# Sort logits and Q0 emptied by VectorE between two softmaxes, queries ahead of turned probabilities, own keys not waiting for mixing

## The chip, the cores and the metric

One core of a Trainium2 chip. The metric is the device time of one execution in microseconds (us): 1079.39 is the median of 3 runs of the kernel before (1075.55 to 1079.74).

## The reference, cut to what matters

x is 16 batches of 256 tokens of 128 features. Each batch goes through a modulated layer norm, an attention with 16 heads of 64, a gated residual, a second norm and a mixture of 8 experts with a shared expert. Four heads attend locally (buckets of 4 tokens with their neighbours), twelve attend to their own bucket and to one mixed for it by a softmax over sort logits R:

```python
feats = jnp.concatenate([bq.sum(2), bk.sum(2)], axis=-1)
R = jax.nn.relu(jnp.einsum('bud,bdv->buv', feats, W))
R = jax.nn.softmax(R, axis=-1)
bk_r = jnp.einsum('buv,bvtd->butd', R, bk)
bv_r = jnp.einsum('buv,bvtd->butd', R, bv)
bk2 = jnp.concatenate([bk_r, bk], axis=2)
bv2 = jnp.concatenate([bv_r, bv], axis=2)
dots2 = jnp.einsum('buie,buje->buij', bq, bk2) * dh ** (-0.5)
attn2 = jax.nn.softmax(dots2, axis=-1)
sink_out = jnp.einsum('buij,buje->buie', attn2, bv2)
```

## The kernel before, in words

The program is written out by hand for each engine, with semaphores between them. After loading weights and a prologue come "slots", one for each batch b from -1 to 15. A slot is a software pipeline: it attends for batch b ("att"), prepares keys, values and queries of batch b+1 ("prep"), makes the sort matrix R of batch b+2 ("sort") and finishes the second norm and gate logits of batch b-1 ("post"). Slots 0 to 13 have att, prep and sort; slot 14 has no sort, slot 15 only att and post, slot -1 no att. The slots end at about 730 us; then come the choice of tokens by the gate and the expert stage, which the diff does not touch.

Each engine runs its own list in order. TensorE writes PSUM banks: three that ScalarE empties in turn (open_a waits until the use three before has been emptied), two that VectorE empties in turn (open_v, counted by vec_evac; the order of uses is S0 to S7, R, Q0 to Q3, out), two for turned probabilities (ptbank) and one for probabilities times values, which the second norm's transposes and the gate logits share (pvbank).

TensorE in a slot (L1638): transposes of the next xT (L1410), scores of 8 head pairs (L1550 local, L1553 sorted) with mixing (mix, L1483) and bucket features (L1430) between them, the bucket transposes (L1418), then a wait until mix5 has been emptied (L1672), own_keys for pairs 0 to 2 (project, L1450, three matmuls each) and sorted_keys (L1509), the sort logits R (L1441), own keys 3 to 5, queries Q0, sorted keys, Q1, local keys, and then turned probabilities (prob_turn: local ones L1572, sorted ones L1574) with Q2 and Q3 between the first ones, probabilities times values (L1590), values (L1518, L1521), second_turn (L1608), local values (L1493), gate_logits (L1611 to L1619), r_turn (L1471) and the output projection (L1599).

VectorE in a slot (L750): it empties the scores (L648, L651) and compacts them (L655); soft_start (L663) takes maxima and subtracts them; soft_finish (L676) sums, inverts and multiplies for the sorted scores (Sc; L678, L680, L682) and then for the local ones (Lx; L685, L687, L689, which lets prob_turn 0 go); r_start (L621) empties R (L624), takes its maximum (L627) and subtracts it (L629); queries_out copies Q0 to Q3 from PSUM (L695); then r_finish, the norms, the bias and, when the output is there, the residual (L708, L711).

ScalarE (L1234): evictions of the mixes, features and keys (evac, L1116), the two exponentials of the softmaxes (L1184), that of R (r_exponent, L1145), the local keys, the turned probabilities (prob_turned, L1199) in this order, then values, second norm, local values, gate_logits (L1211), in_order (L1131, L1132) and r_turned (L1155).

GpSimd makes the six spread probability tensors Pe of a slot (L478, 128x512 each) as soon as L682 is done. SP stores the second norm's rows when gate_logits has copied them (lg_evac).

prob_turn alternates between two banks and opens one when its last use but one has been emptied:

```python
before = HP * b + u - 1
if not isinstance(before, int) or before > 0:
    pe.wait_ge(pt_evac, before)
o = ptbank[u % 2]
```

Of the kernel before, what the change touches and what calls it, by code (L numbers as in the profile page):

```python
# [15 lines left out]
NB, NT, D = 16, 256, 128  # L16
# [3 lines left out]
HP, LP, SP_ = H // 2, LH // 2, SH // 2  # L20
# [68 lines left out]
def adaln_sinkhorn_moe(nc, x_d, wq_d, wkv_d, wout_d, bout_d, sortw_d, gatew_d, w1_d, b1_d, w2_d, b2_d,  # L89
                       ws1_d, bs1_d, ws2_d, bs2_d, c_d, wmod_d, out_d):  # L90
    ctx = ExitStack()
    with ctx:
# [456 lines left out]
        def _(dve):  # L549
# [68 lines left out]
                dve.wait_ge(hT_ready, n + 1)  # L618
                v.tensor_tensor(hT_lo, hT_in, hT_hi.bitcast(F32), ALU.subtract).then_inc(hlo_ready, 1)

            def r_start(n, use, bk):  # L621

                dve.wait_ge(vec_full, use + 1)
                v.tensor_scalar(Rx[:].rearrange("p h v -> p (h v)"), bk[:, 0:SP_ * NU], 0.0, None,  # L624
                                ALU.max).then_inc(vec_evac, 1)
                dve.wait_ge(vec_evac, use + 1)
                v.tensor_reduce(r_max[:, :], Rx[:], AX, ALU.max).then_inc(r_step, 1)  # L627
                dve.wait_ge(r_step, 3 * n + 1)
                v.tensor_tensor(Rx[:], Rx[:], r_max[:, :, None].to_broadcast([P, SP_, NU]), ALU.subtract).then_inc(r_sub, 1)  # L629
# [43 lines left out]
                v.tensor_tensor(l_flat, l_flat, l_max[:, :, None].to_broadcast([P, NL, WIN]),  # L673
                                ALU.subtract).then_inc(l_sub, 1)

            def soft_finish(b):  # L676
                dve.wait_ge(s_exp, b + 1)
                v.tensor_reduce(sc_sum[:, :], sc_flat, AX, ALU.add).then_inc(s_step, 1)  # L678
                dve.wait_ge(s_step, 3 * b + 2)
                v.reciprocal(sc_inv[:, :], sc_sum[:, :]).then_inc(s_step, 1)  # L680
                dve.wait_ge(s_step, 3 * b + 3)
                v.tensor_tensor(sc_flat, sc_flat, sc_inv[:, :, None].to_broadcast([P, NS, 2 * W]),  # L682
                                ALU.mult).then_inc(s_prob, 1)
                dve.wait_ge(l_exp, b + 1)
                v.tensor_reduce(l_sum[:, :], l_flat, AX, ALU.add).then_inc(l_step, 1)  # L685
                dve.wait_ge(l_step, 3 * b + 2)
                v.reciprocal(l_inv[:, :], l_sum[:, :]).then_inc(l_step, 1)  # L687
                dve.wait_ge(l_step, 3 * b + 3)
                v.tensor_tensor(l_flat, l_flat, l_inv[:, :, None].to_broadcast([P, NL, WIN]),  # L689
                                ALU.mult).then_inc(l_ready, 1)  # L690
# [50 lines left out]

            dve.wait_ge(w_ld, 32)
            v.tensor_copy(w_hi, w_all[:, 0:2 * HD]).then_inc(split_step, 1)
            r_start(0, 0, vbank[0])
            r_finish(0)
            dve.wait_ge(split_step, 1)
            v.tensor_tensor(w_lo, w_all[:, 0:2 * HD], w_hi.bitcast(F32), ALU.subtract).then_inc(split_step, 1)
# [2 lines left out]
            def slot(b):  # L750
                att, prep, sort, norm, post = slot_kinds(b)
                n, m = b + 1, b + 2
                av, vu = a_uses(prep, sort), v_uses(att, prep, sort)
                offset = v_parity(b)

                def use(name):
                    return v_base(b) + vu[name], vbank[(offset + vu[name]) % 2]

                def bucket_sums():
                    dve.wait_ge(act_evac, a_base(b) + av["xT"] + 1)  # L760
                    hidden_sum(m)

                if att:
                    for w in range(PAIRS):
                        scores_out(b, w, (use(f"S{2 * w}"), use(f"S{2 * w + 1}")))
                        if w == 0 and sort:
                            bucket_sums()
                    soft_start(b, v_base(b) + vu["S1"] + 1)
                    soft_finish(b)
                    if not prep:  # L770

                        dve.wait_ge(s_prob, b + 1)
                        dve.wait_ge(pt_full, HP * b)
                        for j in range(EARLY, SP_):
                            v.tensor_tensor(*spread_of(j), ALU.mult).then_inc(rest_ready, 1)
                elif sort:
                    bucket_sums()
                    first_norm([2, 3], 2 * LN1)
                if sort:
                    r_start(m, *use("R"))  # L780
                if prep:
                    for k in range(HP // 2):
                        queries_out(k, *use(f"Q{k}"))
                if sort:
                    r_finish(m)
                if norm:

                    dve.wait_ge(act_full, a_base(b) + av["xT"] + 1)
                    xhat(m + 1)
                if post:  # L790
                    second_norm(b - 1)
                if att:
                    bias(b)
                    residual(b, *use("out"))
                if sort:
                    low_part(m)
# [298 lines left out]
        def _(act):  # L1095
# [115 lines left out]
            def gate_logits(m):  # L1211
                act.wait_ge(lg_full, m + 1)
                a.copy(logits[:, bass.ds(m * TPB, TPB), :], pvbank[:, 0:TPB * E].rearrange("p (t e) -> p t e", t=TPB))

                act.wait_ge(row_st, 16 * (m + 1))
                a.copy(h2_row[:, :, :], pvbank[:, NT:2 * NT].rearrange("p (t d) -> p t d", t=TPB)).then_inc(lg_evac, 1)
# [16 lines left out]

            def slot(b):  # L1234
                att, prep, sort, _, post = slot_kinds(b)
                m = b + 2
                au = a_uses(prep, sort)

                def use(name):
                    return a_base(b) + au[name], abank[au[name] % 3]  # L1240

                if sort:
                    turn(m, *use("xT"))
                if prep:
                    mixed(use, range(4))
                if sort:
                    features(use)
                if prep:
                    mixed(use, (4, 5))
                if sort:  # L1250
                    buckets_out(use)
                if prep:
                    keys(use, range(3))
                if att:
                    exponents(b)
                if prep:
                    keys(use, range(3, SP_))
                if sort:
                    r_exponent(m)
                if prep:  # L1260
                    local_keys(use)
                if att:
                    pv = (pvbank, vbank[(v_parity(b) + v_uses(att, prep, sort)["out"]) % 2])
                    for u in range(HP):
                        prob_turned(b, u)
                        if u % 2 == 1 and u >= 5:
                            heads_out(b, u // 2 - 2, pv[(u // 2 - 2) % 2])
                    for k in range(PAIRS - 2, PAIRS):
                        heads_out(b, k, pv[k % 2])
                if prep:  # L1270
                    values(use)
                if post:

                    second_norm(b - 1)
                if prep:
                    local_values(use)
                if post:
                    gate_logits(b - 1)
                if sort:
                    in_order(m, a_base(b) + au["VL1"] + 1)  # L1280
                    r_turned(use)

            slot(-1)
            for b in range(0, FIRST_LOOP):
# [93 lines left out]
        def _(pe):  # L1378
# [259 lines left out]
            def slot(b):  # L1638
# [8 lines left out]
                def vuse(name):  # L1647
                    return v_base(b) + vu[name], vbank[(offset + vu[name]) % 2]
# [18 lines left out]
                if prep:  # L1667

                    if not att:
                        pe.wait_ge(split_step, 2)  # L1670
                    pe.wait_ge(hlo_ready, n + 1)
                    pe.wait_ge(act_evac, a_base(b) + au["mix5"] + 1)  # L1672
                    for j in range(3):
                        own_keys(j, use)
                    for j in range(3):
                        sorted_keys(j, use)
                if sort:
                    sorting(a_base(b) + au["feat1"] + 1, *vuse("R"))
                if prep:
                    for j in range(3, SP_):  # L1680
                        own_keys(j, use)
                    queries(0, *vuse("Q0"))
                    for j in range(3, SP_):
                        sorted_keys(j, use)
                    queries(1, *vuse("Q1"))
                    local_keys(use)
                if att:
                    prob_turn(b, 0)
                if prep:
                    queries(2, *vuse("Q2"))  # L1690
                if att:
                    prob_turn(b, 1)
                if prep:
                    queries(3, *vuse("Q3"))
                if att:

                    pv = (pvbank, vuse("out")[1])
                    for u in (2, 3):
# [20 lines left out]
                    second_turn(b - 1, 4 * b + 3)  # L1719
                if prep:  # L1720
                    local_values(use)
                if post:
                    gate_logits(b - 1)
                if sort:
                    r_turn(m, use)
                if att and prep:
                    output(b, *vuse("out"))
                if post:

                    pe.wait_ge(lg_evac, b)  # L1730

            slot(-1)

# [5 lines left out]
                slot(b)  # L1739
            for b in range(AFTER_LOOP, NB):  # L1740
                slot(b)
            second_turn(NB - 1, 4 * NB)
            gate_logits(NB - 1)

# [208 lines left out]
```

## Time and profile before

| what | value |
|---|---|
| median of 3 runs | 1079.39 us |
| profiled execution, its own time | 1077.95 us |
| its span, first to last instruction | 1076.2 us |
| mean granted TensorE clock over the span | 0.946 |
| busy: TensorE, VectorE, ScalarE, GpSimd | 901.2, 676.5, 577.2, 327.9 us |

In the rows further down, a row of a timeline gives the start in us from the span's start, the busy time in us, the engine (PE is TensorE, DVE VectorE, ACT ScalarE, POOL GpSimd), the line, the operation, the output and inputs, the count of merged instructions, and in brackets the idle time of the engine ahead of it with what ended it. PEclk is the granted clock as a share of full speed.

### The profile page before, as it was taken

The numbers are of one execution on the slowest core, as the hardware profiler recorded it, in microseconds if no ns is written. First come the engines' busy times: TensorE is split into PE (matmuls) and PEld (weight loads), VectorE is DVE, ScalarE is ACT, GpSimd is POOL, SyncE is SP. The second block draws the span as 40 slices with busy tenths as digits, with TensorE's granted clock in tenths as the row PEclk, the third lists the DMA queues.
The fourth block names the chain that finished last, engine by engine and source line by source line (L and its number), as shares of the span: only waits on it lengthen the run. The fifth ranks groups of instructions, "written<-read, shape, count | busy, mean of one in ns | idle before, by whom it ended". The sixth has DMA issues, their size and how long they took to land.

```text
span 1076.2 us, 32922 instructions
## 1 busy us (share of the span) xinstructions
PE 901.2 (84%) x11827; PEld 781.9 (73%) x11828; DVE 676.5 (63%) x2000; ACT 577.2 (54%) x1286; POOL 327.9 (30%) x282
## 2 busy tenths in 40 slices
PE   4889999999899999998998999856968887887750
PEld 3668878778788787786787877846868776886750
DVE  6673864955847649559467485475766665655626
ACT  3566665666566666665666665423535544454430
POOL 2320202202202112022022020200017777777771
PEclk8899999999999999999999999977989999899995
DMA  9400000000000000000000000204002322233238
GB/s 292 141 2 3 2 6 5 0 5 4 1 5 0 5 5 0 5 5 0 5 0 5 5 3 6 94 10 116 2 12 37 41 40 40 35 41 41 40 38 236
DMA packets 52994, 35.84 MB, mean 33 GB/s; under 512 B 8836, under 2 KB 48832, under 8 KB 52816
## 3 DMA queue, kind: packets, MB, share of 16 engines
q1 hardware_dynamic: 38304, 23.89, 7.4%
q0 software_dynamic: 12800, 9.83, 6.8%
q10 hardware_dynamic: 1840, 1.44, 0.5%
q8 instruction: 33, 0.54, 0.2%
q14 instruction: 17, 0.14, 0.0%
HBM read 21.69 MB, written 13.46 MB: 33 GB/s over the span
## 4 chain that ended last, share of the span: by engine, by line
PE 52%; DVE 24%; issue 11%; DMA 6%; DVEq 4%; ACT 2%; SPq 1%; POOL 0%; POOLq 0%
PE bank L1521 7%; PE bank L1590 6%; PE bank L1599 5%; PE bank L1553 5%; PE bank L1574 4%; DMA ffn_sum<-Pe,scatter_at 4%; PE bank L1483 4%; PE bank L1450 3%; PE bank L1493 3%; DVE Mt L651 3%; DVE Sc L655 2%; DVEq L976 2%; PE bank L1883 2%; PE bank L1894 2%; PE bank L1430 2%
## 5 line engine op out<-in xcount | busy, mean ns | idle before, releaser
L1116 ACT COPY mixed_kv<-bank 128x512 f32<-128x512 f32 x288 | 202.8, 769 | 114.1 <-PE bank L1509 50.5
L478 POOL TENSOR_TENSOR Pe<-smask,Sc 128x512 f32<-128x512 f32 x92 | 107.1, 1196 | 374.7 <-DVE Sc L682 374.7
L1450 PE MATMUL bank<-split 128*128 128x256 f32 x768 | 112.8, 293 | 26.9 <-ACT mixed_kv L1116 10.8
L524 POOL DMA_INDIRECT ffn_sum<-Pe,scatter_at x72 | 119.2, 1656 | 34.8 <-issue 14.5
L1450 PEld LDWEIGHTS bank<-split 128*128 128x128 f32 x768 | 97.1, 191 | 43.1 <-DVE Rx L624 15.5
L708 DVE TENSOR_TENSOR x<-bank,gates 128x256 f32<-128x256 f32 x16 | 6.8, 425 | 188.2 <-PE bank L1599 188.2
L1337 ACT ACTIVATE mixed_kv<-bank,biasT 128x128 f32<-128x128 f32 x288 | 82.5, 369 | 53.2 <-PE bank L1883 53.0
L655 DVE TENSOR_REDUCE Sc<-Mt 128x32 f32<-128x512 f32 x96 | 99.6, 1080 | 0.0
L514 POOL DMA_INDIRECT Pe<-ffn_rows,gather_at x72 | 72.5, 1006 | 87.0 <-DVE gather_at L985 65.4
L1521 PE MATMUL bank<-w_all,mixed_kv 128*64 128x64 f32 x1536 | 92.3, 222 | 0.0
L1518 PE MATMUL bank<-w_all,hT 128*64 128x512 f32 (+1 forms) x256 | 90.1, 487 | 0.0
L1521 PEld LDWEIGHTS bank<-w_all,mixed_kv 128*64 128x64 f32 x1536 | 89.6, 138 | 0.0
L1883 PE MATMUL bank<-mixed_kv 128*128 128x128 f32 x576 | 86.2, 298 | 0.0
L1894 PE MATMUL bank<-q_area,mixed_kv 128*128 x576 | 82.9, 289 | 0.5 <-ACT mixed_kv L1337 0.5
L1883 PEld LDWEIGHTS bank<-mixed_kv 128*128 128x128 f32 x576 | 78.2, 211 | 0.7
L1894 PEld LDWEIGHTS bank<-q_area,mixed_kv 128*128 128x128 f32 x576 | 74.7, 202 | 3.4 <-issue 0.7
L980 DVE TENSOR_SCALAR mixed_kv<-w 128x512 f32 x72 | 32.2, 447 | 64.9 <-issue 50.1
L651 DVE TENSOR_TENSOR Mt<-bank,smask 128x512 f32<-128x512 f32 x96 | 61.7, 685 | 14.7 <-PE bank L1553 13.9
L1553 PEld LDWEIGHTS bank<-mixed_kv,q_area 64*64 64x64 f32 x1536 | 42.9, 134 | 37.2 <-issue 37.2
L483 POOL COPY h2T<-h2c 128x256 f32 (+1 forms) x16 | 6.4, 398 | 208.6 <-ACT h2c L1208 208.6
L1331 ACT COPY mixed_kv<-bank 128x128 f32<-128x128 f32 x72 | 20.0, 278 | 80.1 <-PE bank L1876 80.0
L1483 PE MATMUL bank<-RT,hb 64*128 64x512 f32 (+1 forms) x256 | 56.2, 536 | 6.9 <-ACT feats L1116 3.2
(255 smaller groups left out, 1875.6 us busy)
## 6 DMA issues: line engine op xcount, KB each, us to landing
ffn_sum<-Pe SPq DMA_DIRECT2D x2, 2112.0 KB, 18.2
gates<-gate_rows SPq DMA_DIRECT2D x1, 2048.0 KB, 9.6
ffn_rows<-h_row SPq DMA_DIRECT2D x16, 128.0 KB, 1.9
w<-in_L_ffn_W_dram SPq DMA_DIRECT2D x1, 2048.0 KB, 8.1
h2T<-ffn_sum SPq DMA_DIRECT2D x4, 512.0 KB, 5.9
w<-ffn_sum SPq DMA_DIRECT2D x4, 512.0 KB, 6.0
out_dram<-x SPq DMA_DIRECT2D x4, 512.0 KB, 3.2
x<-in_L_attn_x_dram SPq DMA_DIRECT2D x2, 768.0 KB, 9.3
```

The source lines that it names most:

```text
L478: nc.gpsimd.tensor_tensor(*spread_of(j), ALU.mult).then_inc(p_ready, 1)
L524: nc.gpsimd.indirect_dma_start(sums_d[k % 2], bass.IndirectOffsetOnAxis(ap=scatter_at[:, k:k + 1], axis=0), y[k], None, compute_op=ALU.add ...
L651: v.tensor_tensor(Mt[:, s, :], bk[:, :], smask[:, :], ALU.mult).then_inc(vec_evac, 1)
L655: v.tensor_reduce(Sc[:, 2 * (w - 1) + s, :, :].rearrange("p g (s j) -> p (g s) j", j=W), Mt[:, s, :].rearrange("p (x u j) -> p x j u", x=2 ...
L1116: a.copy(out, in_).then_inc(act_evac, 1)
L1450: last = t_.matmul(out, lhsT=w_[:, col:col + P], rhs=of_tokens(h_), start=(k == 0), stop=(k == len(parts) - 1))
L1483: last = t_.matmul(o[s][:, at], lhsT=hb[rows, T * P:(T + 1) * P], rhs=sorts[rows, cols], start=True, stop=True)
L1518: last = t_.matmul(o[own:own + GQ, at:at + (h1 - h0) * DH], lhsT=hT[:, W + GQ * g:W + GQ * (g + 1)], rhs=w_all[:, col + h0 * DH:col + h1 * ...
L1521: last = t_.matmul(o[srt:srt + GQ, at + (j - h0) * DH:at + (j - h0 + 1) * DH], lhsT=hm[:, j, GQ * g:GQ * (g + 1)], rhs=w_all[:, col + j * ...
L1553: last[s] = t_.matmul(o[s][c * GQ:(c + 1) * GQ, at * KEYS:(at + 1) * KEYS], lhsT=q, rhs=K2[rows, u - LP, g * KEYS:(g + 1) * KEYS], start=T ...
L1883: last = t_.matmul(bank[k % 2][:, c * P:(c + 1) * P], lhsT=w1_now[k % 3][:, c * P:(c + 1) * P], rhs=rows_T[k % 2], start=True, stop=True)
L1894: last = t_.matmul(bank[2 + k % 2][:, 0:D], lhsT=hid[k % 2][:, c, :], rhs=w2[:, bass.ds(e, 1), c, :].rearrange("p o d -> p (o d)"), start= ...
```

## The change

Five edits. (1) r_start is split: r_positive (L624's operation) empties R ahead of soft_finish, the rest stays behind it. (2) In slots with att, Q0 is copied inside soft_finish, between the sorted and the local softmax, and Q1 ahead of what is left of r_start. (3) TensorE makes Q2 ahead of prob_turn 0 and Q3 ahead of prob_turn 1. (4) TensorE's wait for mix5 moves from ahead of own_keys 0 to 2 to behind them. (5) gate_logits moves behind r_turn and the output projection on TensorE and behind in_order and r_turned on ScalarE; the wait for its eviction at the end of each slot is dropped, with one left after the last slot.

```diff
-            def r_start(n, use, bk):
+            def r_positive(use, bk):
 
                 dve.wait_ge(vec_full, use + 1)
                 v.tensor_scalar(Rx[:].rearrange("p h v -> p (h v)"), bk[:, 0:SP_ * NU], 0.0, None,
                                 ALU.max).then_inc(vec_evac, 1)
+
+            def r_start(n, use):
+
                 dve.wait_ge(vec_evac, use + 1)
...
-            def soft_finish(b):
+            def soft_finish(b, meanwhile):
...
                                 ALU.mult).then_inc(s_prob, 1)
+                meanwhile()
                 dve.wait_ge(l_exp, b + 1)
...
                     soft_start(b, v_base(b) + vu["S1"] + 1)
-                    soft_finish(b)
+                    if sort:
+                        r_positive(*use("R"))
+                    soft_finish(b, lambda: queries_out(0, *use("Q0")) if prep else None)
...
                 elif sort:
                     bucket_sums()
                     first_norm([2, 3], 2 * LN1)
+                    r_positive(*use("R"))
+                if prep:
+                    for k in range(1 if att else 0, 2):
+                        queries_out(k, *use(f"Q{k}"))
                 if sort:
-                    r_start(m, *use("R"))
+                    r_start(m, use("R")[0])
                 if prep:
-                    for k in range(HP // 2):
+                    for k in range(2, HP // 2):
                         queries_out(k, *use(f"Q{k}"))
...
# ScalarE
-                if post:
-                    gate_logits(b - 1)
                 if sort:
                     in_order(m, a_base(b) + au["VL1"] + 1)
                     r_turned(use)
+                if post:
+                    gate_logits(b - 1)
...
# TensorE
                     pe.wait_ge(hlo_ready, n + 1)
-                    pe.wait_ge(act_evac, a_base(b) + au["mix5"] + 1)
                     for j in range(3):
                         own_keys(j, use)
+                    pe.wait_ge(act_evac, a_base(b) + au["mix5"] + 1)
                     for j in range(3):
                         sorted_keys(j, use)
...
                     local_keys(use)
+                if prep:
+                    queries(2, *vuse("Q2"))
                 if att:
                     prob_turn(b, 0)
                 if prep:
-                    queries(2, *vuse("Q2"))
+                    queries(3, *vuse("Q3"))
                 if att:
                     prob_turn(b, 1)
-                if prep:
-                    queries(3, *vuse("Q3"))
-                if att:
...
                 if prep:
                     local_values(use)
-                if post:
-                    gate_logits(b - 1)
                 if sort:
                     r_turn(m, use)
                 if att and prep:
                     output(b, *vuse("out"))
                 if post:
-
-                    pe.wait_ge(lg_evac, b)
+                    gate_logits(b - 1)
...
+            pe.wait_ge(lg_evac, NB - 1)
             second_turn(NB - 1, 4 * NB)
             gate_logits(NB - 1)
```

## Rows read from the trace of the kernel before

**Rows 1.** Busy time of each engine in two stretches; behind the engines PEclk, DMA share, GB/s.

```profile
100.00:680.00 580.00, 541.48 (x8330) 455.75 (x8331) 384.07 (x832) 362.33 (x632) 102.66 (x97) 1.00 0.01 4
382.00:399.00 17.00, 17.00 (x277) 15.99 (x276) 4.82 (x24) 11.47 (x23) 0.40 (x1) 1.00 0.03 8
```

**Rows 2.** Timeline of TensorE, the middle of one slot.

```profile
367.72 1.33 PE L1450 MATMUL bank<-split 128*128 128x256 f32 x9 [0.78 <-ACT mixed_kv L1116]
...
375.24 1.69 PE L1450 MATMUL bank<-split 128*128 128x256 f32 x12 [0.62 <-DVE Rx L624]
...
377.73 0.98 PE L1450 MATMUL bank<-split 128*128 128x256 f32 x6 [0.36 <-DVE q_area L695]
...
379.71 1.03 PE L1574 MATMUL bank<-ident,Pe 128*128 128x128 f32 x8
```

**Rows 3.** Timeline of TensorE, the end of that slot and the next scores.

```profile
394.28 0.51 PE L1614 MATMUL bank<-gwT,h2c 128*128 128x8 f32 x4
...
394.90 0.82 PE L1471 MATMUL bank<-ident,Rd 128*128 128x128 f32 x6
...
399.13 0.38 PE L1410 MATMUL bank<-ident,xh 128*128 128x128 f32 x2
399.90 0.31 PE L1550 MATMUL bank<-KL,q_area 64*64 64x72 f32 x5 [0.39 <-DVE x L708]
```

**Rows 4.** Timeline of VectorE in the same slot.

```profile
371.13 0.75 DVE L673 TENSOR_TENSOR Lx<-Lx,l_max 128x576 f32<-128x576 f32 x1
371.81 0.34 DVE L678 TENSOR_REDUCE sc_sum<-Sc 128x24 f32<-128x192 f32 x1
...
372.52 0.36 DVE L682 TENSOR_TENSOR Sc<-Sc,sc_inv 128x192 f32<-128x192 f32 x1
372.80 0.75 DVE L685 TENSOR_REDUCE l_sum<-Lx 128x8 f32<-128x576 f32 x1
...
373.81 0.90 DVE L689 TENSOR_TENSOR Lx<-Lx,l_inv 128x576 f32<-128x576 f32 x1
374.64 0.55 DVE L624 TENSOR_SCALAR Rx<-bank 128x384 f32<-128x384 f32 x1
...
375.81 1.27 DVE L629 TENSOR_TENSOR Rx<-Rx,r_max 128x384 f32<-128x384 f32 x1
377.00 1.27 DVE L695 COPY q_area<-bank 128x512 f32<-128x512 f32 x2
```

**Rows 5.** Timeline of ScalarE in the same slot.

```profile
377.11 0.52 ACT L1145 ACTIVATE Rx<-Rx 128x384 f32<-128x384 f32 x1 [1.74 <-DVE Rx L629]
...
378.00 0.58 ACT L1199 COPY PT<-bank 72x512 f32<-72x512 f32 x1
```

**Rows 6.** Timeline of GpSimd, its first, second and fourth product; then L629's durations (min/median/max, ns).

```profile
373.05 1.06 POOL L478 TENSOR_TENSOR Pe<-smask,Sc 128x512 f32<-128x512 f32 x1 [21.66 <-DVE Sc L682]
...
374.06 1.57 POOL L478 TENSOR_TENSOR Pe<-smask,Sc 128x512 f32<-128x512 f32 x1
...
376.62 1.37 POOL L478 TENSOR_TENSOR Pe<-smask,Sc 128x512 f32<-128x512 f32 x1
...
L629 DVE TENSOR_TENSOR Rx<-Rx,r_max x16: 557/1266/1269, 20.9 to 632.1; 128x384 f32<-128x384 f32 x16
```

**Rows 7.** Timeline of TensorE in slot 14, the first turned probabilities.

```profile
673.78 0.63 PE L1572 MATMUL bank<-ident,Lx 128*72 128x128 f32 x4 [0.68 <-DVE Lx L689]
```

**Rows 8.** TensorE's timeline and stretches (as rows 1): prologue, expert stage, last slot.

```profile
37.42 0.55 PE L1450 MATMUL bank<-split 128*128 128x256 f32 x1 [1.86 <-ACT hb L1116]
37.50:40.50 3.00, 3.00 (x13) 2.42 (x15) 0.97 (x5) 0.00 (x0) 0.56 (x3) 0.50 0.30 86
...
1015.16 0.33 PE L1876 MATMUL bank<-ident,Pe 128*128 128x128 f32 x1 [1.77 <-DMA Pe<-ffn_rows,gather_at]
1015.20:1018.00 2.80, 2.48 (x20) 2.29 (x21) 2.62 (x12) 1.41 (x5) 2.23 (x2) 1.00 0.37 48
...
715.35 1.66 PE L1574 MATMUL bank<-ident,Pe 128*128 128x128 f32 x8
```

More of the change, by code:

```diff
@@ L743, in _ @@
             v.tensor_copy(w_hi, w_all[:, 0:2 * HD]).then_inc(split_step, 1)
-            r_start(0, 0, vbank[0])
+            r_positive(0, vbank[0])
+            r_start(0, 0)
             r_finish(0)
```

## The prediction

> **What bounds the kernel now.** I read the page's engine shares first and then went by stretch. [rows 1]: from 100 to 680 us TensorE is busy 541 of 580 us at a granted clock of 1.00 (2.4 GHz), VectorE 384, ScalarE 362. So the sixteen slots are TensorE's, and only its waits there can be won. The second half of a slot has none: 382 to 399 us is 17.00 of 17.00. The first half has three that the change speaks of [rows 2]: 0.78 us ahead of the own keys (ScalarE's mix5), 0.62 us ahead of Q1 (VectorE has not emptied R), 0.36 us ahead of Q2 (Q0 not emptied). The waits are counted to the modelled end of the matmul before, and back-to-back rows overlap by about 0.16 us, so filling one is worth that much more. A fourth, 0.39 us, lies at the slot's end behind the output [rows 3]. VectorE's row of operations [rows 4] shows why Q1 and Q2 wait: the softmax, the r_max and the subtraction of L629 stand ahead of the copies.
>
> All times below are those of the slot from 357 us on; 14 slots (0 to 13) have this form.
>
> **End of the slot.** gate_logits costs TensorE 394.28 to 394.90 = 0.62 us [rows 3]. It goes behind the output, so the output ends and VectorE's residual starts 0.62 us sooner. The scores started 0.77 us after the transposes of xT were begun (399.13 to 399.90), waiting for the residual. Now VectorE would let them go at 399.90 - 0.62 = 399.28, while TensorE does gate_logits up to 399.13 and then two transposes, 0.38 us less 0.13 of overlap: 399.38. Gain 0.52 us. It comes after slots 1 to 13; after slot 14, which has no xT, the whole 0.62: 13 x 0.52 + 0.62 = **-7.4 us**. On ScalarE, gate_logits moves past in_order and r_turned and now stands ahead of the next xT eviction, two short copies; behind that eviction ScalarE waits for TensorE's mixes anyway, which covers them. r_turn is 0.62 us earlier; r_finish, for which it waits, stands right behind the copies of Q on VectorE [rows 4], some ten microseconds ahead. SP's store of the rows waits for the same copies and goes some 4 us later; a slot of 42 us covers it. The wait for lg_evac at the end of a slot had been met long before: nothing.
>
> **Own keys.** j=0 needs mix4's bank only, evicted one copy sooner; j=1 still waits for mix5's bank. So 3 of 9 matmuls (1.33 us) run ahead: 0.44 us. Filled waits together: 0.44 + 0.78 + 0.52 = 1.74 us, and TensorE would be ready for the third turning of probabilities (L1574), which started at 379.71, at 377.97.
>
> **What that turning waits for instead.** It needs the bank of the first one, which ScalarE empties, and ScalarE's queue is unchanged: exponent of R, local keys, then that copy [rows 5]: the exponent at 377.11, the copy at 378.00 to 378.58. The exponent waits for L629 on VectorE. The change takes L624 out from ahead of L627, but puts the copies of Q0 and Q1 ahead of it. So I lay VectorE's row anew. L624 at 371.81; L678 at 372.28; L682 at 372.99; Q0's copy at 373.27 (0.61 us to the next, half of the pair's 1.27); L685 at 373.88; L689 at 374.89 (the 1.01 us from L685 as before). That copy doesn't wait: TensorE's sorted keys, which follow Q0, ended at 374.62 (375.24 less the wait of 0.62), 12 matmuls of about 0.12 us put Q0's end at 373.2, and it now comes 0.44 sooner.
>
> Here GpSimd comes in. Its six products start 0.17 us after L682 ends: now 373.52 instead of 373.05. [rows 6]: a product takes 1.06 us, but the second took 1.57 and the fourth 1.37, and these are the ones that met L689 and L629. Both of these read two tensors in SBUF. L689 took 0.90 where L673, the same shape, takes 0.75 before the products begin; L629 took 1.27 in the slots and 0.56 where there is no product (its shortest). L629 ended 0.42 us after the third product did, L689 0.60 us after the first: each waits for the product to end, and the next product for it. Laid anew, the second product runs from 374.53 to 375.59 and L689 issues inside it, 0.36 us after its start: it ends at 375.59 + 0.60 = 376.19 (before: 374.71). Q1's copy at 376.11, L627 at 376.72, L629 at 377.31; the fourth product begins at 377.08, so L629 ends at 378.14 + 0.42 = 378.56, against 377.08. Bounds for that shift of 1.48: 0.24 if neither meets a product (0.75 and 0.56 us), 1.09 if each is held as long as in the rows of before, 2.5 if L629 loses to one more product. I take 1.48, as the median of L629, 1.27, says that the slots repeat the pattern.
>
> The Trainium skill ("SBUF — State Buffer", two separate sides) says that a VectorE operation with two SBUF inputs and a GpSimd operation that reads SBUF exclude each other, and that the loser is held for the whole of the other's instruction. By it the shift is 1.48; by the holds read off the old rows, unchanged, 1.09; the trace agrees with it in L629's 1.27 against 0.56.
>
> Then ScalarE: exponent 378.59, the copy 0.89 later, 379.48 to 380.06, and the third turning starts at 380.1, the fourth (one copy later) in step: **+0.42 us** a slot, x 14 = +5.9 us. In slot 14, without R, the first turning waits already for L689 [rows 7]; this moves back by one copy and its hold, about 1.0 us, of which 0.4 is covered by Q1 and Q2 being done sooner: +0.6 us. The prologue slot waits on loads and masks: nothing. So far the sum is -7.4 + 5.9 + 0.6 = -0.9 us.
>
> **The clock.** The three short waits become one of 380.1 - 378.2 (end of the second turning) = 1.9 us. [rows 8]: in the prologue a wait of 1.86 us, with TensorE busy on both sides, was followed by a granted clock of 0.50 (1.2 GHz), from 37.5 to 40.5 us at the least. A wait of 1.77 us in the expert stage was not: 1.00 behind it. 1.9 us is at that edge. A fall would lie on the turnings and weighted values, which nothing covers. Eight transposes of L1574 took 1.66 us at 0.50 and 1.03 in the slot [rows 2, 8], a ratio of 1.6; with some 3.4 us at the lower level 2.1 us of work are done and 1.3 lost. Between no slot (lower end) and all 14 (+18.2) I take half, since the wait is at the edge: 7 x 1.3 = **+9.1 us**.
>
> The Trainium skill ("TensorE: Matmul & The Clock Gate", the closing table of advice) asks only that gaps between bursts of matmuls stay below a length that this wait does not reach; by it no slot falls and the sum would be 1077.0. The prologue's fall speaks against it.
>
> **Sum.** The profiled execution took 1077.95 us (span 1076.2 and 1.75 around it), 1.4 below the median of 1079.39: 1077.95 - 0.9 + 9.1 = 1086.2, say **1086**.
>
> **Rivals.**
> - No or few falls (0 to 4 slots): 1077 to 1082.3, no change. For it: a wait of 1.77 us left the clock alone, and mine need be only 0.15 us shorter. Against: 1.86 us did not.
> - Faster: L689 keeps its short hold. Its place is the moment at which it issues against the second product's start; more than 0.36 us sooner, or at the product's very end, and it gets the port at once. With 1.09 the third turning starts at 379.7 as before, the wait is 1.5 us and no fall follows: 1077.95 - 7.4 + 0.6 = 1071. With L629 free as well (0.24) it starts 0.84 us sooner: 14 x 0.84 more, 1059. Against: 0.36 us is more than any spread that these rows show.
> - The change does what its parts say, all waits go and ScalarE's queue is no bar: 14 x 1.74 + 7.4 less, 1046. Against: the exponent stands ahead of the copies in ScalarE's program.
> - Falls in nearly all slots: 1095; L629 losing to a further product (1.0 us more a slot), with them: 1109.
>
> **How the numbers follow.** Forecast (5 to 11 falls) 0.42; few falls 0.28; faster 0.24 (1071: 0.13, 1059: 0.07, 1046: 0.04); nearly all slots 0.04, a further product 0.02. So faster by over 0.5% 0.24, within it 0.28, slower 0.48; 0.5%, 5.4 us, is about what a measurement of this kernel can tell from no change. The likeliest case alone spans 1083.5 to 1091.4. The range leaves out the two fastest cases and the slowest: 1066 to 1095.
>
> **What would show it.** Right: L629 ends near 1.5 us later against the scores and ScalarE's exponent after it; TensorE's waits at L1450 gone (but for a short one ahead of the second own keys) and one of 1.8 to 2.0 us ahead of L1574, released by ScalarE's copy; the clock at 0.50 for some 3.4 us behind it in about half the slots; scores 0.9 us behind the output's end without a wait. Wrong: L689 at 0.75 to 0.90 us, or the granted clock at 1.00 throughout, or L1574 waiting for nothing.

## The result and the profile after

The kernel after takes 1101.68 us (median of 4 runs, 1099.78 to 1104.14), the kernel before beside it 1079.57 (4 runs, 1075.55 to 1084.58). The ratio is 1.0204, 95% interval 1.0156 to 1.0252: slower by 1.6 to 2.5%, 15.7 us above the predicted 1086 and outside the range of 1066 to 1095. The profiled execution of after took 1104.14 us (span 1102.4), 26.2 more than that of before (1077.95).

Line numbers of after: L624 empties R, L693 is the last multiplication of the local softmax (L689 of before), L632 the subtraction from R (L629 of before), L699 a copy of Q, L1156 R's exponent, L1210 a turned probability's copy, L1583 and L1585 the local and sorted turnings (L1572 and L1574 of before), L1601 probabilities times values, L1625 and L1629 gate_logits, L1421 the transposes of xT, L1561 the first scores.

A turning is a transpose of probabilities (prob_turn), the third one the first of the sorted ones; a fall is a stretch in which the granted clock goes to 0.50. First TensorE's timeline in the middle of a slot, which answers to [rows 2]:

```profile
335.11 0.62 PE L1461 MATMUL bank<-split 128*128 128x256 f32 x3
336.04 0.97 PE L1461 MATMUL bank<-split 128*128 128x256 f32 x6 [0.31 <-ACT mixed_kv L1127]
...
342.51 2.42 PE L1461 MATMUL bank<-split 128*128 128x256 f32 x18
344.77 0.60 PE L1583 MATMUL bank<-ident,Lx 128*72 128x128 f32 x4
345.23 0.98 PE L1461 MATMUL bank<-split 128*128 128x256 f32 x6
346.05 0.60 PE L1583 MATMUL bank<-ident,Lx 128*72 128x128 f32 x4
348.49 1.14 PE L1585 MATMUL bank<-ident,Pe 128*128 128x128 f32 x8 [1.84 <-ACT PT L1210]
349.56 1.15 PE L1601 MATMUL bank<-PT,VL 72*64 72x64 f32 x32
350.64 1.09 PE L1585 MATMUL bank<-ident,Pe 128*128 128x128 f32 x8
351.67 1.15 PE L1601 MATMUL bank<-q_area,mixed_kv 128*64 128x64 f32 x32
352.75 0.66 PE L1585 MATMUL bank<-ident,Pe 128*128 128x128 f32 x4
```

Of the three waits of before, 0.31 us of the first is left, ahead of the second own keys; the queries wait for nothing. In their place stands one wait of 1.84 us ahead of the third turning. It is there in all 14 slots, at 1.84 to 1.85 us (1.94 in slots 0 and 13).

Next the same rows one slot earlier, and then the windows view (us, busy time of TensorE, weight load, VectorE, ScalarE and GpSimd with their counts, granted clock, DMA share, GB/s) of that stretch, of the one behind it, and of 100 to 680 us:

```profile
302.70 1.82 PE L1585 MATMUL bank<-ident,Pe 128*128 128x128 f32 x8 [1.84 <-ACT PT L1210]
304.45 1.98 PE L1601 MATMUL bank<-PT,VL 72*64 72x64 f32 x32
306.36 1.97 PE L1585 MATMUL bank<-ident,Pe 128*128 128x128 f32 x8
308.26 1.80 PE L1601 MATMUL bank<-q_area,mixed_kv 128*64 128x64 f32 x32
310.00 1.09 PE L1585 MATMUL bank<-ident,Pe 128*128 128x128 f32 x8
```

```profile
302.90:309.70 6.80, 6.80 (x74) 6.02 (x75) 5.63 (x25) 3.06 (x6) 0.17 (x1) 0.50 0.00 0
309.80:315.00 5.20, 5.20 (x124) 4.97 (x122) 0.00 (x0) 2.97 (x6) 0.00 (x0) 1.00 0.00 0
...
100.00:680.00 580.00, 543.94 (x8059) 458.87 (x8061) 365.69 (x794) 349.77 (x613) 95.94 (x91) 0.96 0.01 3
```

The wait is the same 1.84 us, but behind it the granted clock is 0.50 (1.2 GHz) for some 6.8 us, and the same four groups take 310.00 - 302.70 = 7.30 us instead of 352.75 - 348.49 = 4.26: 3.0 us lost. Eight of the 14 slots have such a fall, each some 6.8 us long, and last 45.79 us from scores to scores in the mean; the others last 42.76. That is 8 x 3.03 = 24.2 us of the 26.2.

VectorE and ScalarE ahead of that wait, against [rows 4, 5]:

```profile
340.17 0.55 DVE L624 TENSOR_SCALAR Rx<-bank 128x384 f32<-128x384 f32 x1
...
341.63 0.68 DVE L699 COPY q_area<-bank 128x512 f32<-128x512 f32 x1
...
343.25 1.32 DVE L693 TENSOR_TENSOR Lx<-Lx,l_inv 128x576 f32<-128x576 f32 x1
344.50 0.68 DVE L699 COPY q_area<-bank 128x512 f32<-128x512 f32 x1
345.10 0.54 DVE L630 TENSOR_REDUCE r_max<-Rx 128x6 f32<-128x384 f32 x1
345.67 1.26 DVE L632 TENSOR_TENSOR Rx<-Rx,r_max 128x384 f32<-128x384 f32 x1
```

```profile
346.96 0.52 ACT L1156 ACTIVATE Rx<-Rx 128x384 f32<-128x384 f32 x1 [3.63 <-DVE Rx L632]
347.39 0.57 ACT L1127 COPY KL<-bank 128x512 f32<-128x512 f32 x1
347.85 1.07 ACT L1210 COPY PT<-bank 72x512 f32<-72x512 f32 x2
```

The multiplication takes 1.32 us where it took 0.90; the subtraction ends at 346.93. Scores began at 325.58 here and at 357.22 in the slot of before, so that is 21.35 us into the slot against 19.86: 1.49 later. ScalarE sits idle for 3.63 us, in the last 1.6 of them with the first turned bank full (its turning ended at 345.37) and its copy in the queue behind R's exponent.

The slot's end, TensorE's timeline, against [rows 3]:

```profile
367.40 0.51 PE L1625 MATMUL bank<-gwT,h2c 128*128 128x8 f32 x4
367.77 0.42 PE L1629 MATMUL bank<-ident,h2c 128*128 128x128 f32 x2
368.02 0.38 PE L1421 MATMUL bank<-ident,xh 128*128 128x128 f32 x2
368.33 0.36 PE L1561 MATMUL bank<-KL,q_area 64*64 64x72 f32 x8
```

The output ends where gate_logits begins, and the scores follow 0.93 us later without a wait.

### The profile page after: what moved, and what is told of

Its sections match the earlier page's. It is cut to its first block, busy times and chain, and to the rows that moved or that the text cites. A ratio compares the mean times of both kernels' runs of the same rounds, so it can differ in the third digit from the quotient of the medians.

```text
span 1102.4 us, 32919 instructions
## 1 busy us (share of the span) xinstructions
PE 926.5 (84%) x11827; PEld 798.4 (72%) x11828; DVE 681.1 (62%) x2000; ACT 578.7 (52%) x1286; POOL 327.3 (30%) x282
## 4 chain that ended last, share of the span: by engine, by line
PE 45%; DVE 24%; issue 12%; DMA 9%; ACT 3%; DVEq 3%; POOL 1%; SPq 1%; POOLq 0%; ACTq 0%
PE bank L1601 7%; DMA ffn_sum<-Pe,scatter_at 7%; PE bank L1532 6%; PE bank L1585 6%; PE bank L1610 5%; PE bank L1564 5%; PE bank L1494 3%; PE bank L1504 3%; DVE Mt L654 2%; DVE Sc L658 2%; DVEq L987 2%; DVE q_area L699 2%; DVE Rx L632 2%; PE bank L1441 1%; PE bank L1529 1%
## 5 line engine op out<-in xcount | busy, mean ns | idle before, releaser
L1461 PEld LDWEIGHTS bank<-split 128*128 128x128 f32 x768 | 96.3, 190 | 19.2 <-ACT mixed_kv L1127 8.1
L1585 PE MATMUL bank<-ident,Pe 128*128 128x128 f32 x384 | 66.7, 329 | 26.3 <-ACT PT L1210 26.3
L1891 PE MATMUL bank<-mixed_kv 128*128 128x128 f32 x576 | 81.9, 288 | 1.0 <-DVE mixed_kv L991 1.0
L1585 PEld LDWEIGHTS bank<-ident,Pe 128*128 128x128 f32 x384 | 51.6, 167 | 34.4 <-ACT PT L1210 25.3
L1891 PEld LDWEIGHTS bank<-mixed_kv 128*128 128x128 f32 x576 | 74.1, 201 | 2.1 <-ACT mixed_kv L1342 1.1
```

Source lines behind the costliest of these rows:

```text
L1461: last = t_.matmul(out, lhsT=w_[:, col:col + P], rhs=of_tokens(h_), start=(k == 0), stop=(k == len(parts) - 1))
L1585: last = t_.transpose(o[:, g * P:(g + 1) * P], Pe[:, u - LP, g * KEYS:(g + 1) * KEYS], ident[:, :])
L1891: last = t_.matmul(bank[k % 2][:, c * P:(c + 1) * P], lhsT=w1_now[k % 3][:, c * P:(c + 1) * P], rhs=rows_T[k % 2], start=True, stop=True)
```

## The experiments

The theory was: one long wait, made by ScalarE's order and lengthened by GpSimd's products, lets TensorE's clock fall; nearly all of the loss is the falls. The rivals: the loss is the wait itself or work that runs at the wrong time; moving the own keys costs by itself; the gain of gate_logits was never there. Each experiment edits the kernel after, but for one that edits before. The kernel before took between 1074.61 and 1079.57 us (medians) beside them, so where two kernels were measured at different times, the difference is taken from the kernel before beside each.

**The wait filled (e1), and work behind it (e4, e10, e11, e14).** Nobody reads the results of the added matmuls. e1 puts 12 ahead of the third turning, so that TensorE is busy in the wait:

```diff
+            def filler(count):
+                for _ in range(count):
+                    t_.matmul(pvbank[:, 0:NT], lhsT=w_hi[:, 0:P], rhs=hT_hi, start=True, stop=True)
...
                     prob_turn(b, 1)
+                    if prep and sort:
+                        filler(12)
```

> The changed kernel with 12 matmuls of the projections' shape, whose results nobody reads, in TensorE's wait of 1.84 us ahead of the third turning (12 x 0.135 = 1.6 us). Clock theory: the wait is all but filled, the granted clock does not fall in the slots, the 8 slots of 45.8 us go back to 42.7, and the time is that of the changed kernel less 8 x 3.0: 1077 to 1079 us. Rival, the wait itself and what stands late behind it costs, whatever the clock: 1100 to 1102, unchanged.

Measured: 1075.85 us (10 runs, 1073.12 to 1079.04) beside 1075.51 for before, ratio 0.999 (0.9972 to 1.0008). TensorE's timeline in a slot (lines behind the edit are four further down; L1571 is the added matmuls), and the windows view:

```profile
333.86 0.60 PE L1587 MATMUL bank<-ident,Lx 128*72 128x128 f32 x4
334.21 1.67 PE L1571 MATMUL bank<-split 128*128 128x256 f32 x12
336.30 1.14 PE L1589 MATMUL bank<-ident,Pe 128*128 128x128 f32 x8 [0.41 <-ACT PT L1210]
```

```profile
100.00:660.00 560.00, 542.62 (x8251) 459.33 (x8241) 367.65 (x797) 349.64 (x614) 96.09 (x91) 1.00 0.01 3
```

The third turning still waits for ScalarE, 0.41 us behind the last added matmul; only the idling is gone. The granted clock is 1.00 throughout, and with the falls go some 22 us (after takes 22.1 more than the kernel before beside it, e1 0.3). So the loss is the clock, and not the later turning: that alone would have stayed.

e4 and e11 (the same kernel, one execution each) leave the wait and put 16 such matmuls behind the third turning; e10 puts 9 there, and e14 16 transposes of ident in their place:

```diff
                     for u in (2, 3):
                         prob_turn(b, u)
+                        if u == 2 and prep and sort:
+                            filler(16)
```

> The changed kernel with 16 projection matmuls, results unread, right behind the wait, between the third and the fourth turning (2.1 us at full clock; the fourth turning waits 0.5 us there anyway). It asks why a fall lasted 6.8 us and not 3.4 as in the prologue, where projections stood behind it. If the kind of work behind the wait decides: falls of 3.4 us, about 1.3 to 2 us each, 1077 + 14 x 1.6 + 8 x 1.6 = about 1112 us. If a fall lasts 6.8 us in a slot whatever stands behind: about 1077 + 22 + 8 x 3 = 1123 us. If the falls go, the wait alone does not make them: 1100.

> The fourth experiment with 9 projection matmuls behind the wait (1.2 us) instead of 16, since there a single look showed one fall in 14 waits of 1.85 us. If what stands behind the wait keeps the clock up, again 0 to 3 falls, near 1077 + 14 x 1.0 = 1091 us. If the single look was chance, 5 to 11 falls; by their length (3.4 us with projections behind, 6.8 without) it can still be told whether the work behind a wait sets how long a fall lasts: 1100 to 1115 us.

> The fourth experiment once more: 0 to 2 falls and 1104 to 1108 us if it was not chance, 5 or more falls of 3.4 us and 1113 to 1125 us if it was.

> The fourth experiment with 16 unread transposes instead of projections behind the wait, which stays 1.85 us. If projections behind a wait keep a fall short: falls of 6.8 us here. If it was something else about that kernel: falls of 3.4 us. 1100 to 1125 us either way.

Measured: e4 1107.51 us, e10 1100.86, e11 1105.99, e14 1110.54, each with 14 waits of 1.84 to 1.94 us. e4 had one fall in the slots, e10 six, e11 three, e14 three, all some 3.4 us long. The one of e4, windows view:

```profile
437.05:440.35 3.30, 3.30 (x26) 2.97 (x26) 2.77 (x17) 0.53 (x1) 0.00 (x0) 0.50 0.00 0
440.45:443.00 2.55, 2.55 (x62) 2.31 (x60) 1.54 (x6) 1.13 (x3) 0.00 (x0) 1.00 0.00 0
```

These four were to tell why the falls of after last 6.8 us: the thought was that dense projections behind the wait end a fall sooner than turnings do. e14 speaks against the kind of work, since only transposes were added there, which is what the turnings are, and its falls are as short. But all four have matmuls added behind the third turning's start, and their 13 falls all last some 3.4 us, where the eight of after, which begin in the same stretch (from the third turning's start to 1.4 us behind it; those of the four from 0.1 ahead of it to 1.5 behind), all last some 6.8. So added work of either kind goes with the shorter fall; why it does stays open. The time of e4 fits the price of a short fall: the 16 matmuls make a slot without a fall 44.63 us instead of 42.76, 26.2 in 14 slots, the fall costs 1.5, and 1107.51 - 26.2 - 1.5 = 1079.8, as the profiled execution of after without its falls (1104.14 - 24.2 = 1079.9).

**The length of the wait (e2, e8, e12, e13).** e2 undoes the fourth edit alone; e8 is the same kernel in another execution:

```diff
                     pe.wait_ge(hlo_ready, n + 1)
+                    pe.wait_ge(act_evac, a_base(b) + au["mix5"] + 1)
                     for j in range(3):
                         own_keys(j, use)
-                    pe.wait_ge(act_evac, a_base(b) + au["mix5"] + 1)
```

> The changed kernel with the wait for mix5 back ahead of own_keys 0 to 2: TensorE gets to the third turning 0.44 us later, so its wait there is 1.4 us instead of 1.84, and the turning starts at the same time. Clock theory: no fall behind 1.4 us, and giving back a gain makes the kernel faster: 1077 to 1079 us. Rival, the late chain over ScalarE costs by itself: 1100 to 1102; second rival, what TensorE loses ahead of the wait is lost: 1106 to 1108.

> The same kernel as the second experiment, whose executions lay between 1080 and 1094 us, one of them profiled without a fall. If its spread is the clock, a profiled execution shows waits of 1.55 us in all slots and as many falls as (its time less 1080) / 3.0. Rival: the spread comes from elsewhere, with no falls at 1088 to 1094.

Measured: e2 1088.64 us (4 runs, 1080.36 to 1093.65) beside 1075.51, ratio 1.0128 (1.0083 to 1.0173); e8 1096.75. The third turning in the profiled execution of e2, the one of 1080.36:

```profile
295.57 1.14 PE L1585 MATMUL bank<-ident,Pe 128*128 128x128 f32 x8 [1.55 <-ACT PT L1210]
...
100.00:660.00 560.00, 521.42 (x8103) 439.97 (x8105) 366.91 (x796) 348.43 (x612) 95.88 (x91) 1.00 0.01 3
```

And in e8, with the windows behind it:

```profile
255.67 1.14 PE L1585 MATMUL bank<-ident,Pe 128*128 128x128 f32 x8 [1.56 <-ACT PT L1210]
...
257.50:260.80 3.30, 3.30 (x36) 2.85 (x34) 2.70 (x17) 1.28 (x3) 0.00 (x0) 0.50 0.00 0
260.90:262.50 1.60, 1.60 (x32) 1.36 (x28) 1.23 (x4) 0.56 (x2) 0.00 (x0) 1.00 0.00 0
```

Both expectations missed: in e2 the wait is 1.55 and not 1.4 us and the time lies between those of the theory and its rivals; in e8 nine falls of 1.5 us stand where (1096.75 - 1080) / 3.0 gives 5.6. The same kernel with much the same waits (1.55 to 1.58 us in 12 slots, 1.79 to 1.84 in slots 0 and 13): no fall in one execution, nine in the other, eight of them behind the shorter waits. The falls last some 3.4 us, and a slot with one lasts 44.29 us instead of 42.76, 1.5 more; 9 x 1.53 = 13.8 of the 16.4 us between the two executions. The falls of e8 don't keep step with the slots: those of slots 1 to 5 begin 1.5 to 1.9 us behind the start of the third turning, each some 0.1 us later in its slot than the one before, slots 6 and 7 have none, and slots 8 to 10 go the same way from 1.8 us on. So it seems to matter, beside the length of a wait, at what moment it comes; no run tests this. e12 and e13 shorten the wait with the filler of e1, 2 and 4 matmuls in place of 12.

> The changed kernel with 2 unread projection matmuls ahead of the third turning's wait, so that it is 1.57 us long and all else is as in the changed kernel. If the length of the wait sets the length of a fall: falls of 3.4 us as in the eighth experiment, 0 to 14 of them. If own keys mattered there instead: falls of 6.8 us.

> The same with 4 matmuls, a wait of 1.3 us. If a wait below 1.5 us leaves the clock alone: no falls, 1076 to 1080 us. If falls only become rarer with the length: 1 to 6 falls, 1080 to 1090 us.

Measured: e12 1086.09 us, waits of 1.60, two falls of some 3.4 us, which begin 1.8 and 1.9 us behind the third turning's start; e13 1076.78, waits of 1.37, none (one execution each; before 1074.61 beside them). The two falls are 3 us of the 9.3 between them; the rest lies outside the 14 slots. Nor does one execution without a fall show that 1.37 us is short enough, as e2 had none behind 1.55 either.

**What makes the wait (e3, e6, e7).** e3 puts R's exponent behind the fourth turned copy on ScalarE:

```diff
-                if sort:
+                if sort and not att:
                     r_exponent(m)
...
                         prob_turned(b, u)
+                        if u == 3 and sort:
+                            r_exponent(m)
```

> The changed kernel with ScalarE's exponent of R moved behind its fourth copy of turned probabilities, so that the copies no longer wait for VectorE's subtraction. Theory: the wait of 1.84 us and the falls both go, the third turning starts 1.2 to 1.7 us sooner in 14 slots: 1053 to 1061 us, faster than both kernels. Rival, another engine is late next (GpSimd's products, or r_finish behind the later exponent): 1070 to 1079, with TensorE's wait ahead of L1585 put down to it.

Measured: 1056.31 us (4 runs), ratio 0.9811 (0.9774 to 0.9848). TensorE's turnings (two lines further down: L1585 is here a local turning, L1587 a sorted one) and the windows view:

```profile
324.10 0.60 PE L1585 MATMUL bank<-ident,Lx 128*72 128x128 f32 x4
324.53 0.60 PE L1587 MATMUL bank<-ident,Pe 128*128 128x128 f32 x4
325.37 0.65 PE L1587 MATMUL bank<-ident,Pe 128*128 128x128 f32 x4 [0.24 <-ACT PT L1210]
...
100.00:640.00 540.00, 524.18 (x8108) 441.44 (x8104) 370.55 (x798) 354.79 (x615) 96.04 (x91) 1.00 0.01 3
```

The third turning follows the second without a wait, the fourth after 0.24 us; no fall, and a slot takes 41.1 us. So it was ScalarE's order that made the wait.

e6 lets GpSimd's six products start only when the local softmax is done:

```diff
                 pool.wait_ge(s_prob, b + 1)
+                pool.wait_ge(l_ready, b + 1)
```

> The changed kernel with GpSimd's products waiting for the local softmax (l_ready) as well, so that L693 cannot meet a product. By the prediction's step on holds: L693 takes 0.75 to 0.80 us instead of 1.33, the subtraction of R ends some 1.2 us sooner against the slot, the wait ahead of the third turning shrinks to about 0.6 us, no falls, 1059 to 1064 us. Rival, the products are late for the last turnings then: a wait put down to L478 and 1066 to 1076. If the holds come from elsewhere, L693 stays at 1.3 us and the time at 1100.

Measured: 1061.31 us (4 runs), ratio 0.9854 (0.9826 to 0.9882). The two VectorE operations in question (lines one further down; minimum/median/maximum in ns) and the turning:

```profile
L694 DVE TENSOR_TENSOR Lx<-Lx,l_inv x16: 757/758/761, 75.5 to 694.7; 128x576 f32<-128x576 f32 x16
...
L633 DVE TENSOR_TENSOR Rx<-Rx,r_max x16: 557/604/616, 21.0 to 617.1; 128x384 f32<-128x384 f32 x16
...
328.42 1.14 PE L1586 MATMUL bank<-ident,Pe 128*128 128x128 f32 x8 [0.72 <-ACT PT L1211]
```

In after the medians are 1326 and 1260 ns; here 758 and 604, and the wait is 0.72 us instead of 1.84. So the products make 1.1 us of the wait.

e7 puts R's maximum and subtraction ahead of Q1's copy again:

```diff
-                if prep:
-                    for k in range(1 if att else 0, 2):
-                        queries_out(k, *use(f"Q{k}"))
                 if sort:
                     r_start(m, use("R")[0])
                 if prep:
-                    for k in range(2, HP // 2):
+                    for k in range(1 if att else 0, HP // 2):
```

> The changed kernel with r_start ahead of Q1's copy (Q0's stays between the softmaxes). The subtraction starts 0.6 us sooner, the third turning by up to as much (by 1.0 us if it loses to one product less); but Q3 waits for Q1's copy, which is later by r_start. Clock theory: the wait of 1.84 us is cut into two below 1.5 us, no falls, 1068 to 1077 us. Rival, any late VectorE chain here costs: 1090 and more.

Measured: 1074.66 us (9 runs), ratio 0.997 (0.9951 to 0.9989). TensorE's timeline, lines three further up:

```profile
332.41 0.98 PE L1458 MATMUL bank<-split 128*128 128x256 f32 x6 [1.19 <-DVE q_area L699]
...
334.50 0.66 PE L1582 MATMUL bank<-ident,Pe 128*128 128x128 f32 x4 [0.23 <-ACT PT L1207]
```

TensorE's wait goes back to the queries: 1.19 us ahead of Q3 and 0.23 ahead of the fourth turning, neither followed by a fall. Which engine TensorE waits for can be chosen; in one piece of 1.84 us it costs some 25 us more than in these two (22.1 above the kernel before and 2.9 below it).

**gate_logits alone (e5).** The fifth edit made on the kernel before:

```diff
-                if post:
-                    gate_logits(b - 1)
                 if sort:
                     r_turn(m, use)
...
                 if post:
-
-                    pe.wait_ge(lg_evac, b)
+                    gate_logits(b - 1)
```

(and the same move on ScalarE, with the one wait left after the last slot).

> The kernel before with the fifth edit alone: gate_logits behind r_turn and the output on TensorE, behind in_order and r_turned on ScalarE, no wait for lg_evac in the slots. By the prediction's step for the end of the slot: the 0.39 us ahead of L1550 goes and 0.52 us a slot is won, 7.4 us in all, so 1068 to 1070 us beside 1075.5. Rival, the scores wait for the residual all the same or the later xT eviction holds the mixes: 1075 to 1078.

Measured: 1069.72 us (4 runs) beside 1077.60, ratio 0.992 (0.9899 to 0.9942): 7.9 us less, and in the slots 42.24 us instead of 42.69. This part of the change is good by itself.

**Both orders (e9).** The edits of e3 and e6 together.

> The third and the sixth experiment together: ScalarE's exponent of R behind the fourth copy, and GpSimd's products behind the local softmax. If both do no more than take away the same wait, the time is that of the third experiment, 1054 to 1058 us. Rival, they add, because VectorE's chain is late for something else too: 1048 to 1053. Second rival, the later products now hold up TensorE: above 1058, with a wait on L478.

Measured: 1054.89 us (4 runs, 1054.26 to 1056.74) beside 1076.07, ratio 0.9805 (0.9783 to 0.9826), granted clock 1.00 in the slots. It is the fastest version, 21 us below before and some 43 below after, but gains little over e3 alone (1056.31; 40.96 us a slot instead of 41.10). A likely reason, not tested, is that once ScalarE doesn't stand behind the subtraction, nothing that TensorE needs soon stands behind the held operations.

## Why the prediction was wrong

The direction and the mechanism were as forecast; the time was 15.7 us too low, nearly all of it because one term, the clock, was sized at +9.1 and measured +24.2. In the profiled execution, on which the sum was built, it was 18 too low: 15.1 by the clock and 2.9 by the other terms.

- **The failed step**: "with some 3.4 us at the lower level 2.1 us of work are done and 1.3 lost". Each fall lasted some 6.8 us and cost 3.0. The number of falls was nearly right (8 for 7), but by luck: half of 14 was taken for want of anything better, and runs with the same wait of 1.84 us had one, three and six, the two executions with 1.55 none and nine. The fall of [rows 8] was seen from 37.5 to 40.5 us "at the least", and that one row was taken as the length of all. That fall did last 3.4 us (the granted clock was 1.00 again from 40.8), but one fall, with other work behind it, gave no upper bound; with 6.8 us the same working would have given 7 x 2.6 = 18, and 1095, the edge of the range. Even a fall of 3.4 us costs 1.5 (e8), not 1.3.
- **End of slot**, -7.4: e5 shows -7.9 alone (6.2 to 10.9 by its interval), and 0.45 us in a slot where 0.52 was forecast. In the kernel after, the output ends 0.51 us sooner against the third turning (predicted 0.62) and the scores follow 0.93 us behind it (0.87): in that slot 0.35 of the 0.52 are kept. Where the 0.17 goes was not followed up.
- **Chain over ScalarE**: predicted 1.48 us for the subtraction, measured 1.49; predicted +0.42 us for the third turning, measured 348.49 - 325.58 = 22.91 against 379.71 - 357.22 = 22.49, +0.42. (The prediction's own times, 380.1 and 379.71, give 0.39.) The multiplication was forecast at 1.30 and took 1.32.
- **The single wait**: forecast 1.9 us, measured 1.84.
- **Sum without the clock**: forecast -0.9, measured about +2: the 14 slots without their falls are 1.3 us longer together, 0.6 of it in slot 0, where there is no gate_logits to move, and 0.07 in a slot like the one shown (0.10 shorter was forecast: the 0.17 of the slot's end); slot 14 is +0.17 (the forecast's +0.6 less 0.62), and some 0.5 lies outside the slots.
- **The rivals**: few falls was refuted by eight; that L689 keeps its short hold, by 1.33 us; that ScalarE's queue is no bar, by the wait. e3 shows what this last case would be worth: with the bar away 1056, where 1046 was given without the waits that stay.

Two pages weighed in the prediction: the rule of the Trainium skill ("SBUF — State Buffer", two separate sides), that a VectorE operation with two SBUF inputs and a GpSimd operation that reads SBUF exclude each other for the whole instruction, is borne out: 1326 ns beside the products and 758 without them (e6), while the copies from PSUM beside them stay at 0.68 us. The advice of the Trainium skill ("TensorE: Matmul & The Clock Gate", the closing table of advice) on how long a gap between bursts may be would have allowed this wait; e8, e12 and after measured falls behind waits of 1.55 to 1.94 us, and here the measurement decides.

What stays open: why the falls of after last some 6.8 us where all those of e4, e8, e10, e11, e12 and e14 last some 3.4. Those of e4, e10, e11 and e14 have added work behind the wait, those of e8 and e12 begin later (1.5 to 1.9 us behind the third turning's start, where after's begin within 1.4); no run takes one of the two away from the other. And open is why the same waits of 1.55 us are followed by none or by nine, but for the sign in e8 that the moment of a wait counts.

## What to carry to other kernels

Before merging short waits of TensorE into one, add up how long the one will be: three waits of 0.36 to 0.78 us cost their own length, and one of 1.84 us cost 1.5 or 3.0 us more wherever the clock fell. Look for what stands ahead of the releasing copy in its engine's queue, since an exponent that nobody needs yet was worth some 41 us here (e3: 19.2 us below the kernel before, where after lies 22.1 above it). Where a wait can't be removed, matmuls that nobody reads, put into it, can be cheaper than idling (e1).

## What was not expected of the hardware

Idling cost more than work: 12 unread matmuls in each of 14 slots made the kernel some 22 us faster (from 22.1 to 0.3 above the kernel before). The clock's answer to a wait isn't fixed: with waits of 1.55 us the granted clock fell in no slot of one execution and in nine of another (1080.36 and 1096.75 us), with 1.60 in two, with 1.37 in none, and with 1.84 in one to eight of 14, for some 3.4 or 6.8 us. The times of e2 spread by 1.2% (1080.36 to 1093.65), where the other kernels with several runs spread by 0.2 to 0.8%, after with its wait of 1.84 us by 0.4%.
